# One feed-forward tile fewer in block 1, one more in the tail

## What was changed

`TILES` gives the tiles of each block, `STAGE` the tile beside which a block computes Q. All bounds go down by one. Block 1 loses WO(3), F1(2) and F2(1), and its WO(2) stands ahead of F1(1) where it stood behind it; the tail gets a line with F1(26), WO(27) and F2(25).

```diff
--- before.py
+++ after.py
@@ -28,8 +28,8 @@
 DMA = ("CONST", "SG", "SH", "LK", "LX", "LAO", "AOS", "OUT", "SPL", "LXT", "WRO", "WRQ", "WQS", "WOS", "YTD", "HTD", "QTD")
 
 
-TILES = {1: (0, 3), 2: (3, 7), 3: (7, 11), 4: (11, 15), 5: (15, 19), 6: (19, 23), 7: (23, 27), 8: (27, 32)}
-STAGE = {2: 4, 3: 8, 4: 12, 5: 16, 6: 20}
+TILES = {1: (0, 2), 2: (2, 6), 3: (6, 10), 4: (10, 14), 5: (14, 18), 6: (18, 22), 7: (22, 26), 8: (26, 32)}
+STAGE = {2: 3, 3: 7, 4: 11, 5: 15, 6: 19}
 
 SH_SLOT = (0, 1, 2, 3, 0, 1, 2, 4, 0, 1, 4, 0, 4, 0, 4, 0)
 PROLOGUE_BANKS = tuple(range(6))
@@ -317,9 +317,8 @@
             jobs += [(0.0, put, "sp", "WRO", 1), (0.0, put, "sp", "LX", 0), (0.0, put, "sp", "LX", 1)]
             jobs += [gap(3.0), (0.6, qt, 10), gap(4.0), (0.0, lao, 0), (0.0, lao, 1), (0.6, qt, 11), gap(3.0)]
             jobs += WO(0) + [gap(1.0)] + WO(1) + [gap(2.5), (0.0, ytd, 0), gap(2.0)] + F1(0) + [(0.0, ytd, 1), (0.0, lao, 2)]
-            jobs += [gap(1.0)] + F1(1) + [gap(2.0)] + WO(2) + htd2(0)
-            jobs += [(0.0, lao, 3), gap(4.0)] + F2(0)[:8] + [(0.0, ytd, 2)] + F2(0)[8:] + htd2(1)
-            jobs += WO(3) + F1(2) + F2(1)[:8] + [(0.0, ytd, 3)] + F2(1)[8:] + htd2(2)
+            jobs += [gap(1.0)] + WO(2) + [gap(1.0)] + F1(1) + htd2(0)
+            jobs += [(0.0, lao, 3), gap(2.0)] + F2(0)[:6] + [(0.0, ytd, 2)] + F2(0)[6:] + htd2(1)
         elif p < NB:
             for T in range(*TILES[p]):
                 new = T == TILES[p][0]
@@ -353,6 +352,7 @@
                     jobs += F2(T - 1)[:8] + tail + F2(T - 1)[8:]
                 jobs += htd2(T)
         if p == NB:
+            jobs += [(0.0, lao, 27)] + F1(26) + WO(27) + F2(25)[:10] + [(0.0, ytd, 27)] + htd2(26) + F2(25)[10:]
             jobs += [(0.0, lao, 28), (0.0, lao, 29)] + F1(27) + F2(26)[:10] + htd2(27) + F2(26)[10:]
             jobs += WO(28) + F2(27)[:10] + [(0.0, ytd, 28)] + F2(27)[10:] + WO(29) + F1(28)
             jobs += [(0.0, lao, 30)] + WO(30) + [(0.0, ytd, 29)] + F1(29)[:10] + htd2(28) + F1(29)[10:]
```

## The computation

```
x = x + attention(layernorm(x))        # 16 heads of 64, 4 groups of K and V
x = x + ffn(layernorm(x))

attention: xn = layernorm(x); q = xn @ Wq; k, v = split(xn @ Wkv)
           q = layernorm(q); k = layernorm(k)          # per head
           softmax(q k^T / 8) v, then @ Wout
ffn:       bitlinear(gelu(bitlinear(y, w1)), w2)       # 1024 -> 4096 -> 1024
bitlinear: einsum(quant_act(x), quant_weight(w))
           quant_act: x * 127 / max|row|, rounded; quant_weight: w / mean|w|, to -1, 0, 1
```

## Where the time went without the edit

| | before |
|---|---|
| time, median of three | 1948.81 us |
| profiled execution: time, span | 1952.04 us, 1950.5 us |
| TensorE busy | 1825.7 us (94%) |
| ScalarE busy | 1387.1 us (71%) |
| VectorE busy | 1138.4 us (58%) |
| TensorE busy in 100 us, 700 to 800 | 99.36 us, granted clock 1.00 |
| TensorE busy in 50 us, 300 to 350 | 40.02 us, granted clock 0.89 |
| exponential of 128x1024 on ScalarE | 1112 ns each, 1024 of them |

### Profiler output for the unedited kernel

How to read it: one execution, slowest core, us unless ns; L and a number is a source line. 1 busy time by engine, 2 the same in 40 slices (tenths; PEclk the granted TensorE clock), 3 DMA queues, 4 the chain that set the end, 5 groups by cost and what they waited for, 6 DMA issues and landing times.

```text
span 1950.5 us, 42447 instructions; the slowest of 8 cores (1939.4 to 1950.5 us)
## 1 busy us (share of the span) xinstructions
PE 1825.7 (94%) x16036; PEld 853.9 (44%) x16036; DVE 1138.4 (58%) x1745; ACT 1387.1 (71%) x1445; POOL 147.7 (8%) x126
## 2 busy tenths in 40 slices
PE   3888887879999999999999999999999999999999
PEld 2444343334444444444444444444444444444444
DVE  7878787874366555645555646654555545544562
ACT  3688796667777777777777777777777787875221
POOL 3532111000001000100001000100000000000000
PEclk9898898989999999999999999999999999999999
DMA  8999948752432424252434234232434232224332
GB/s 279 275 297 311 296 151 275 231 148 50 104 93 72 75 56 107 73 120 49 98 98 111 59 74 123 60 72 50 112 90 115 52 80 55 55 50 94 83 73 60
DMA packets 257287, 230.52 MB, mean 118 GB/s; under 512 B 225472, under 2 KB 225728, under 8 KB 249280
## 3 DMA queue, kind: packets, MB, share of 16 engines
q1 hardware_dynamic: 257088, 227.81, 43.9%
HBM read 135.51 MB, written 36.70 MB: 88 GB/s over the span
## 4 chain that ended last, share of the span: by engine, by line
PE 74%; DVE 9%; issue 6%; DMA 5%; ACT 5%; POOL 0%; SPq 0%; DVEq 0%; ACTq 0%; POOLq 0%
PE PA L861 20%; PE PA L875 16%; PE PS L754 11%; PE PV L770 11%; PE PA L848 5%; PE PA L826 4%; PE PS L875 2%; ACT P L918 2%; PE PS L861 2%; DVE s_tmp L1271 2%; ACT H L926 1%; PE PA L796 1%; DMA X<-x 1%; DMA QB<-scr_x 1%; PE PV L861 1%
## 5 line engine op out<-in xcount | busy, mean ns | idle before, releaser
L918 ACT ACTIVATE P<-PS,s_nbnd 128x1024 bf16<-128x1024 f32 x1024 | 1083.9, 1112 | 352.1 <-PE PS L754 350.0
L861 PE MATMUL PA<-W,YB 128*128 128x512 fp8e4 x1808 | 459.1, 383 | 9.5 <-DMA YB<-YB 5.0
L875 PE MATMUL PA<-W,HT 128*128 128x512 fp8e4 x1792 | 434.2, 380 | 0.0
L770 PEld LDWEIGHTS PV<-V,P 128*128 128x128 bf16 x8192 | 319.7, 98 | 154.3 <-issue 56.1
L754 PE MATMUL PS<-QB,K 64*128 64x512 bf16 x2048 | 333.3, 387 | 31.9 <-ACT P L918 29.4
L770 PE MATMUL PV<-V,P 128*128 128x65 bf16 x8192 | 349.5, 195 | 13.3 <-DVE AO L1097 13.1
L1259 DVE TENSOR_SCALAR H<-PA,s_c 128x512 f32<-128x512 f32 x216 | 161.1, 749 | 286.7 <-PE PA L861 286.0
L861 PEld LDWEIGHTS PA<-W,YB 128*128 128x128 bf16 x1808 | 149.5, 98 | 225.7 <-issue 102.2
L875 PEld LDWEIGHTS PA<-W,HT 128*128 128x128 bf16 x1792 | 155.4, 98 | 201.2 <-issue 52.3
L754 PEld LDWEIGHTS PS<-QB,K 64*128 64x128 bf16 x2048 | 69.8, 94 | 234.5 <-issue 225.3
L1070 POOL TENSOR_TENSOR XQ<-XS 128x1024 f32<-128x1024 f32 x32 | 69.7, 2178 | 1180.2 <-DVE XS L1189 1175.8
(11 more groups left out here) (166 smaller groups left out, 1256.4 us busy)
## 6 DMA issues: line engine op xcount, KB each, us to landing
X<-x SPq DMA_DIRECT2D x52, 512.0 KB, 5.2
W<-w1t SPq DMA_DIRECT2D x18, 1024.0 KB, 11.7
W<-w2t SPq DMA_DIRECT2D x16, 1024.0 KB, 13.0
y<-X SPq DMA_DIRECT2D x32, 512.0 KB, 2.9
WR<-scr_wo SPq DMA_DIRECT2D x6, 2048.0 KB, 7.9
WR<-scr_wq SPq DMA_DIRECT2D x5, 2048.0 KB, 9.4
H<-w1t SPq DMA_DIRECT2D x8, 1024.0 KB, 15.4
scr_ao<-AO SPq DMA_DIRECT2D x8, 1024.0 KB, 7.0
```

Source lines behind the costliest of these rows:

```text
L770: ins = q.matmul(out=PVr[:, r, 65 * t:65 * t + 65], lhsT=P[:, i % 4, 512 * r + 128 * t:512 * r + 128 * t + 128], rhs=V[:, s, 2 * pr + r, k ...
L861: ins = q.matmul(out=o, lhsT=YT[:, c], rhs=W1[:, c, 512 * n:512 * n + 512], start=(c == 0), stop=(c == 7))
L875: ins = q.matmul(out=o, lhsT=HTc[T >= DIRECT and T % 2][:, c], rhs=W2[:, c, 512 * h:512 * h + 512], start=(c == 0), stop=(c == 31))
L918: q.activation(out=P[:, i % 4], in_=PS[:, i % 2], func=AF.Exp, bias=nbnd[:, 0:1], scale=0.125).then_inc(sems["EXP"], 1)
```

## On the chip

Slower: a run takes 1.5% more time than it did.

The changed kernel takes 1978.27 us (median of four runs) against 1949.4 us for the kernel before beside it: the ratio is 1.0148, 95% interval 1.0129 to 1.0166. It is slower by about 29 us.

The account below looks back on a forecast made before the run. The prediction took TensorE to bound the steady blocks and the tail, with idle TensorE only in block 1. Its sum was 1948.8 - 36 (block 1) + 40 (tail) = 1953; it said 1952 us, range 1941 to 1961.

Parts of the forecast that it names:

- The one large miss that it described: Strongest way to the other side: block 1 46 us shorter, a tail hole of only 3 us, kernel ending at 1937 us.
- The tail: Stage after block 7: 40 us longer, from 31 us of moved matmuls, about 7 us idle before F1(27), 2 us lower clock.
- The block-1 step: Block 1: 36 us shorter, the 31 us of one feed-forward tile plus 5 us from waits covered by the remaining jobs.
- WO(2)'s new place ahead of F1(1): Block 1: output projection of tile 2 fills the wait behind F1(0), 4.5 us for the eviction of H.
- VectorE would do its statistics ahead of the maxima: Block 1: WO(2)'s statistics run on VectorE before the maxima the wait hangs on; a counter-effect without its own size.
- the extra that was hoped for: Block 1: 5 us gained beyond the 31, from jobs stretched over the waits and WO(2) filling one.
- the floor's sign: Block 1: more attention steps stand without filler, counted against the gain, with no size of its own.

## Review

### Why the prediction was wrong

It said 1952 us (1941 to 1961); the kernel took 1978.27 us, against 1949.4 us for the kernel before. It summed two stages: block 1 (64 attention steps with the jobs of the first feed-forward tiles between them) 36 us shorter, the tail (jobs alone, behind the last attention step) 40 us longer. The one large miss that it described, a block 1 that sheds 46 us, goes to the other side. In what follows WO(T), F1(T) and F2(T) are the output projection and the two feed-forward products of tile T, H is the one buffer of the hidden row, and a unit is four matmuls of 512 columns.

*The tail was right.* It was said to grow by 31 us of matmuls, 7 us of idle time ahead of F1(27) and 2 us of lower clock. It grew by 41.4 us: 31.1 us of matmuls, a wait of 6.9 us ahead of F1(27), and 16 matmuls in 5.41 us instead of 3.62 just behind the hole, in a stretch of 15 us with a granted clock of 0.77. Only a wait of 1.3 us ahead of WO(27) was not foreseen. With WO(27) moved ahead of F1(26), so that VectorE does its statistics early, the tail took 202.5 us instead of 212.8.

*The block-1 step failed.* It said: the tile's 31 us come out of block 1 whole, since that block's trouble is idle TensorE, and the waits that the rest of the jobs now covers give 5 us more, 36 in all. Measured were 13.9 us (222.6 to 208.7). The missing 22 us have three parts.

- About 12 us are ScalarE's floor, and they are the main cause of the missing gain. An attention step without jobs needs about 1.25 us of TensorE (0.60 us for the products S, 0.65 us for PV), but it takes 2.03 us, since its two exponentials of 1.015 us run back to back. A step with two units of jobs takes 2.9 us. So taking two units away, 1.73 us of matmuls, gives back 0.8 or 0.9 us. With nothing but the tile's jobs taken out, order and pace as before, block 1 took 203.5 us: 19.1 us less, not 31. Its last 16 steps were bare, and 16 times the 0.75 to 0.8 us between 1.25 and 2.0 are the 12 us. There, in 25 us of bare steps, ScalarE was busy 24.98 us and TensorE 17.02. With exponentials of half the width in block 1, which leaves out half of its softmax and keeps all matmuls, the same removal gave 24.9 us. So 6 of the 12 us came back with the narrower exponentials. Bare steps still took 1.44 us there, not 1.25, with neither engine full, which is 3 us over 16 steps; the last 3 us are not taken apart.
- 5 us are WO(2)'s new place ahead of F1(1). It was said to fill the wait behind F1(0). On the slowest core it waited itself, 5.8 us for the transpose of its input, and behind it F1(1) waited 8.2 us for H instead of 4.5. With WO(2) back behind F1(1), and the gaps of before around it, the block took 203.9 us instead of 208.7, and the wait for H was 4.5 us again (mean of the 8 cores, 8.4 after the change). That VectorE would do its statistics ahead of the maxima was said, but it was weighed too lightly.
- 5 us are the extra that was hoped for. It came from nowhere: the jobs spread thinner over the steps gave nothing (203.9 us at 1.48 units a step, 203.5 at 1.95).

The prediction saw the floor's sign, "more attention steps stand without filler", and gave it no size of its own. The rows for it were at hand: in the kernel before, bare products S of block 1 stood one a microsecond, each with a wait for an exponential, and the page has 1112 ns for each exponential.

```profile
330.00 0.39 PE L754 MATMUL PS<-QB,K 64*128 64x512 bf16 x2 [0.61 <-ACT P L918]
331.01 0.39 PE L754 MATMUL PS<-QB,K 64*128 64x512 bf16 x2 [0.61 <-ACT P L918]
```

The outcome is then 31.1 + 10.3 us in the tail, less 19.1 us that the tile's work is worth in block 1, plus 4.8 us for WO(2) and 1.5 us in blocks 2 to 7: 28.6 us, against a measured 28.9. Its main cause is that a tile's 31 us of matmuls cost their full time in the tail, where TensorE is alone, and are worth only 19 us in block 1, where ScalarE takes over as soon as they are gone; the 10.3 us of waits and lower clock in the tail are second. VectorE's conversions of the weights, which the thinner jobs also moved ahead of F1(0), are no large part: with fewer of them ahead of it F1(0) started 9 us earlier, and the block got only 1.8 us shorter.

What stays open: the 1.5 us of blocks 2 to 7. The traces put 0.9 us of them into block 2 and 0.5 us into block 6; the other four blocks changed by 0.1 us or less. Seven inputs are loaded twice, one in each of these six blocks and one at the tail's start, for the shifted tiles' two rules both ask for them. As four blocks with such a load kept their length, the load alone is not the cause. No run changed these blocks.

### What to carry to other kernels

Where two engines share a loop, work taken from the busy one is worth its own time only down to the pace of the other; read that pace from a stretch of the loop without the work, and price a move by both ends of it. A stage with idle time on an engine is not a stage that gets shorter by the engine's work. Before a job is moved into a wait, look at what that job waits for and at what it puts on the engine that the wait hangs on.

### What the runs showed of the hardware

- An exponential over 512 columns instead of 1024 took 684 ns instead of 1112, not half. Back to back the next one started 0.59 us later instead of 1.0 us.
- Just behind a hole of 6.9 us 16 matmuls took 5.41 us, 3.62 at the full clock; the granted clock of the 15 us around was 0.77. So this hole cost a quarter more than its length.
- The same startup program ended between means of 278.7 and 284.5 us in eight profiles, a spread as large as some effects looked for. Block 1, where loads of weights run beside attention, differed by up to 11 us between the cores of one execution; the tail without a hole by 0.1 us or less, with the hole of 7 us by 2 to 5 us.
- The double loads show as counts, though hardly in the time:

```profile
XS<-scr_ao SPq DMA_TRANSPOSE x39, 5.0
```

There are 32 tiles, and 32 such loads before the change. The seven more, of 5.0 us to their landing, cost at most 0.1 us in each of four blocks that hold one, and 1.3 us ahead of WO(27), where TensorE waits for it.
